# Two edges of one destination per lane: a graph layer's message sums on VectorE and TensorE

**Profiler page.** The page is one execution under the profiler, slowest core; times in us unless marked ns, Lnnn a source line. Parts: engine busy times, 40 slices in busy tenths (PEclk is TensorE's granted clock), DMA queues, the critical chain, the costliest instruction groups (busy, mean ns, idle before and its releaser), DMA issues.

```text
span 1683.5 us, 22720 instructions
## 1 busy us (share of the span) xinstructions
PE 1651.2 (98%) x7621; PEld 1345.5 (80%) x7621; DVE 1042.8 (62%) x1932; ACT 566.4 (34%) x923; POOL 854.7 (51%) x837
## 2 busy tenths in 40 slices
PE   8999999999899999999999999999999999999997
PEld 7888888887677777888888888878887878888886
DVE  6525401025676666577777773878888676566486
ACT  4221112112333333355455542545555442121100
POOL 0078777767777772365556541776777361000000
PEclk9999999999999999999999999999999999999999
DMA  6323332332121221767757545776867274435643
GB/s 239 117 52 96 96 101 54 96 111 88 39 89 39 89 83 53 246 186 230 238 170 229 172 133 177 210 238 195 250 176 249 84 289 163 150 119 177 245 163 113
DMA packets 114203, 254.30 MB, mean 151 GB/s; under 512 B 25173, under 2 KB 25548, under 8 KB 113958
## 3 DMA queue, kind: packets, MB, share of 16 engines
q0 software_dynamic: 41152, 93.95, 19.9%
q1 hardware_dynamic: 38982, 87.69, 15.3%
q10 hardware_dynamic: 33952, 71.20, 11.4%
HBM read 185.13 MB, written 77.80 MB: 156 GB/s over the span
## 4 chain that ended last, share of the span: by engine, by line
PE 95%; issue 2%; DVE 2%; ACT 1%; DMA 0%; another core or an unknown queue 0%; POOL 0%; DVEq 0%; SPq 0%; ACTq 0%; POOLq 0%
PE PG L672 63%; PE PM L696 10%; PE PG L790 6%; PE PG L764 6%; PE PG L855 5%; PE PM L683 3%; PE PM L750 1%; PE PM L773 1%; PE PM L654 0%; DMA WRAW<-in_L_gnn_weight_dram 0%; PE PM L734 0%; DVE WLO L1095 0%; ACT TALLY L935 0%; DVE DSTHOT L1239 0%; DVE WORK L1249 0%
## 5 line engine op out<-in xcount | busy, mean ns | idle before, releaser
L672 PE MATMUL PG<-WHI,XHI 128*128 128x512 f32 x1600 | 634.1, 396 | 2.1 <-DVE WLO L1095 2.1
L672 PE MATMUL PG<-WHI,XLO 128*128 128x512 f32 x1600 | 624.7, 390 | 0.0
L672 PE MATMUL PG<-WLO,XHI 128*128 128x512 f32 x1600 | 624.4, 390 | 0.0
L672 PEld LDWEIGHTS PG<-WHI,XHI 128*128 128x128 f32 x1600 | 301.0, 188 | 66.0 <-issue 1.7
L672 PEld LDWEIGHTS PG<-WHI,XLO 128*128 128x128 f32 x1600 | 300.7, 188 | 63.3
L672 PEld LDWEIGHTS PG<-WLO,XHI 128*128 128x128 f32 x1600 | 301.0, 188 | 60.4
L1095 DVE TENSOR_TENSOR WLO<-WRAW,WHI 128x512 fp32r<-128x512 f32 x176 | 121.4, 695 | 287.4 <-ACT WHI L897 261.5
L904 ACT ACTIVATE STAGE<-PG 128x512 f32<-128x512 f32 x200 | 118.9, 595 | 420.6 <-PE PG L672 402.7
L599 POOL DMA_INDIRECT WORK<-y,REC x176 | 192.5, 1094 | 129.9 <-DVE SPLO L1259 59.5
L599 POOL DMA_INDIRECT RAW<-y,REC x176 | 191.2, 1087 | 98.2 <-DVE SPLO L1259 60.3
L527 POOL DMA_INDIRECT records<-RREC,IDX x160 | 206.7, 1292 | 61.0 <-issue 43.7
(11 more groups left out here) (219 smaller groups left out, 1849.0 us busy)
## 6 DMA issues: line engine op xcount, KB each, us to landing
y<-STAGE ACTq DMA_DIRECT2D x200, 256.0 KB
WRAW<-in_L_gnn_weight_dram SPq DMA_DIRECT2D x30, 1024.0 KB
WORK<-y SPq DMA_DIRECT2D x15, 512.0 KB, 4.0
WRAW<-in_L_gnn_w_gate_dram SPq DMA_DIRECT2D x6, 1024.0 KB
WORK<-x SPq DMA_DIRECT2D x10, 512.0 KB, 4.8
WORK<-in_x_dram SPq DMA_DIRECT2D x9, 512.0 KB, 3.7
XROWS<-in_x_dram SPq DMA_DIRECT2D x9, 512.0 KB
out_dram<-WORK ACTq DMA_DIRECT2D x9, 512.0 KB, 5.2
```

Source lines behind the costliest of these rows:

```text
L672: last = pe.matmul(PG[:, bank, :], lhs[:, k, t * P:(t + 1) * P], rhs[:, j % 2, k, :], start=(k == 0 and n == 0), stop=(k == KT - 1 and n = ...
```

**Timings so far.**

| what | value |
|---|---|
| median of 3 runs (1673.19 to 1679.77) | 1678.6 us |
| the profiled execution's own time | 1685.24 us |
| its span | 1683.5 us |
| TensorE matmul busy | 1651.2 us, 98% |
| VectorE / ScalarE / GpSimd busy | 62% / 34% / 51% |
| TensorE in the chain of waits | 95% |
| granted TensorE clock, mean | 0.996 |

**Task.**

```python
msgs = x[src]
out = x @ root + bias
for r in range(8):
    mask = (edge_type == r)
    sums = segment_sum(msgs * mask[:, None], dst, num_segments=n)
    cnt = segment_sum(mask, dst, num_segments=n)
    out = out + (sums / maximum(cnt, 1.0)[:, None]) @ weight[r]
u = out
z = concatenate([u, x], axis=1) @ w_gate + b_gate
h = tanh(u) * z + x * (1.0 - z)
x = layernorm(x + h)
# then a convolution over the same edges: relu(A_norm @ (x @ W) + b), and another layer norm
```

**Change tried.** Records are sorted by exact destination. Two edges of one destination share a lane: the even one lies in tile 2p, the odd one in tile 2p+1, so a pair of tiles holds 128 lanes, and there are 92 pairs for 88. ScalarE scales the first row, VectorE scales and adds the second, the sum is split into high and low, and two matmuls are left per pair. The weight gather is gone: per chunk of 16 columns the sort looks up, with one-hot matmuls, an edge's start slot and its count, and writes 1/count into the record. The sort runs over 69 tiles of steps in place of 30, and the step numbers move. Four row slots (two buffers each) and four PSUM banks are used in turn.

```diff
-PAIR = 2 * P
-NPAIR = (E + NT * (PAIR - 1)) // PAIR
+NPAIR = (E // 2 + N // 2 + NT * (P - 1)) // P
+SLOTS = 4
-SETUP_STEP = 128
-COUNT_FROM, COUNT_TO = 133, 213
-RUN0_FROM, RUN0_TO = 226, 311
-RUN1_FROM, RUN1_TO = 325, 396
+SORT_TILES = PLACE_TILE + PLACE_TILES * CHUNKS
+SETUP_STEP = 149
+COUNT_FROM, COUNT_TO = 153, 230
+RUN0_FROM, RUN0_TO = 236, 313
+RUN1_FROM, RUN1_TO = 323, 397
 TURN_STEP = 398
-SUMS0_STEP, SUMS1_STEP = 220, 320
+SUMS0_STEP, SUMS1_STEP = 233, 321
...
+            def load_edge_rows(c):
+                pool.dma_start(EDGE_ROWS[:, :, :], edge_d[:, c * CHUNK * EPART:(c + 1) * CHUNK * EPART].partition_broadcast(P)).then_inc(edge_rows_in, 16)
...
-            for b in range(2):
-                scatter_half(0, b, True)
-            for i in range(1, turns):
+            for i in range(turns):
+                pool.wait_ge(pos_ready, i + 1)
+                if i + 1 < turns:
+                    load_edge_rows(i + 1)
                 for b in range(2):
-                    scatter_half(i, b, False)
+                    scatter_half(i, b, i == 0)
...
-            def weight_half(i, b, peeled):
...
                 for tile in range(ETILES):
-                    after(pool, msg_split, tile + run * ETILES - (ROWS - 1))
+                    pair = tile // 2 + run * NPAIR
+                    after(pool, msg_split if tile % 2 else pair_summed, pair - (SLOTS - 1))
                     pool.sem_inc(passed_pool, 1)
                     pool.indirect_dma_start(
-                        out=raw[tile % ROWS], out_offset=None, in_=y_d[0:(run + 1) * YROWS, :],
+                        out=raw[tile % (2 * SLOTS)], out_offset=None, in_=y_d[0:(run + 1) * YROWS, :],
...
-            def message_pair(pair, n, run):
+            def message_pair(pair, slot, run):
                 pair = pair + run * NPAIR
-                pe.wait_ge(pair_ready, pair * 2 + 2)
-                pe.wait_ge(msg_split, pair * 2 + 2)
-                pe.wait_ge(pair_added, pair - 1 + AHEAD)
-                for e in range(2):
-                    for a, part in enumerate((sp_hi, sp_lo)):
-                        last = pe.matmul(PM[:, n % 2, :], ONEHOT[:, n % 2, e, :], part[:, n % 2, e, :],
-                                         start=(e == 0 and a == 0), stop=(e == 1 and a == 1))
-                last.then_inc(pair_done, 1)
+                pe.wait_ge(pair_ready, pair + 1)
+                pe.wait_ge(msg_split, pair + 1)
+                after(pe, pair_added, pair + 1 - SLOTS)
+                pe.matmul(PM[:, slot, :], ONEHOT[:, slot, :], sp_hi[:, slot, :], start=True, stop=False)
+                pe.matmul(PM[:, slot, :], ONEHOT[:, slot, :], sp_lo[:, slot, :], start=False, stop=True).then_inc(pair_done, 1)
+            def histogram(c):
+                pe.wait_ge(chunk_ready, c + 1)
+                after(pe, hist_taken, c)
+                for e in range(CHUNK):
+                    hot = LOCHOT[0:EPART, c % 2, e, :]
+                    pe.matmul(PM[:, 2, e * NT:(e + 1) * NT], hot, GRPHOT[0:EPART, c % 2, e, :], start=True, stop=True)
+                    last = pe.matmul(PM[:, 3, 0:NKEY], hot, KEYHOT[0:EPART, c % 2, e, :],
+                                     start=(c == 0 and e == 0), stop=(c == CHUNKS - 1 and e == CHUNK - 1))
+                last.then_inc(chunk_done, 1)
+            def look_up(c):
+                pe.wait_ge(lanes_ready, c + 1)
+                for e in range(CHUNK):
+                    hot = LANEHOT[:, e, :]
+                    pe.matmul(PM[0:EPART, 0, e * 2 * NT:(e + 1) * 2 * NT], hot,
+                              START_16[:, e, :, :].rearrange("p a g -> p (a g)"), start=True, stop=True)
+                    for part in range(2):
+                        last = pe.matmul(PM[0:EPART, 1 + e // 6, e % 6 * NKEY:(e % 6 + 1) * NKEY], hot, COUNT_16[:, part, :],
+                                         start=(part == 0), stop=(part == 1))
+                last.then_inc(looked_up, 1)
...
-            def msg_high(pair, n, run):
...
+            def scale_row(pair, slot, run):
+                act.wait_ge(got[2 * slot], 16 * (run * NPAIR // SLOTS + pair // SLOTS + 1))
+                nc.scalar.activation(raw[2 * slot], raw[2 * slot], ACT.Copy,
+                                     scale=REC[:, 2 * pair, 1:2].bitcast(F32)).then_inc(row_scaled, 1)
+            def msg_high(pair, slot, run):
+                act.wait_ge(pair_summed, run * NPAIR + pair + 1)
+                after(act, pair_done, run * NPAIR + pair + 1 - SLOTS)
+                nc.scalar.activation(sp_hi[:, slot, :], raw[2 * slot + 1], ACT.Copy).then_inc(msg_hi, 1)
+            def message(pair, run):
+                if pair == 0:
+                    scale_row(0, 0, run)
+                if pair + 1 < NPAIR:
+                    scale_row(pair + 1, (pair + 1) % SLOTS, run)
+                msg_high(pair, pair % SLOTS, run)
...
-            def msg_low(pair, n, run):
...
+            def msg_sum(pair, slot, run):
+                dve.wait_ge(got[2 * slot + 1], 16 * (run * NPAIR // SLOTS + pair // SLOTS + 1))
+                dve.wait_ge(row_scaled, run * NPAIR + pair + 1)
+                V.scalar_tensor_tensor(raw[2 * slot + 1], raw[2 * slot + 1], REC[:, 2 * pair + 1, 1:2].bitcast(F32),
+                                       raw[2 * slot], ALU.mult, ALU.add).then_inc(pair_summed, 1)
+                V.tensor_scalar(ONEHOT[:, slot, :], IOTA[:, 0:P], REC[:, 2 * pair, 2:3].bitcast(F32), None,
+                                ALU.is_equal).then_inc(pair_ready, 1)
+            def msg_low(pair, slot, run):
+                dve.wait_ge(msg_hi, run * NPAIR + pair + 1)
+                V.tensor_tensor(sp_lo[:, slot, :], raw[2 * slot + 1], sp_hi[:, slot, :].bitcast(F32),
+                                ALU.subtract).then_inc(msg_split, 1)
+            def message_step(pair, run):
+                msg_sum(pair, pair % SLOTS, run)
+                if pair >= SLOTS - 1:
+                    msg_add(pair - (SLOTS - 1), pair - (SLOTS - 1), run)
+                msg_low(pair, pair % SLOTS, run)
...
```

More of the change, by code:

```diff
@@ L198, in gnn_resnorm_kernel @@
         PADREC = place("PADREC", [P, ETILES, 4], I32, "split_hi")
[L200 to L211, removed]
+        BEFORE = [place(f"BEFORE{b}", [P, CHUNKS, CHUNK, NT], F32, "work", b * 4 * ECOL * NT) for b in range(2)]
+        EDGE_IN = place("EDGE_IN", [EROWS, 3, 2 * EPART], I32, "work", 4 * ECOL * NT)
+        EDGE_F = place("EDGE_F", [EROWS, 3, 2 * EPART], F32, "work", 4 * ECOL * NT + 3 * KB)
@@ new lines, in gnn_resnorm_kernel, with field @@
+        EDGE_LOC = place("EDGE_LOC", [EROWS, 2 * EPART], I32, "work")
+        EDGE_16 = place("EDGE_16", [EROWS, 2, 2 * EPART], F16, "work", KB)
+        KEY_PART = place("KEY_PART", [EPART, CHUNK, NKEY], F32, "work", 4 * ECOL * NT)
+        GRP_PART = place("GRP_PART", [EPART, CHUNK, 2, NT], F32, "work", 4 * ECOL * NT + 4 * CHUNK * NKEY)
+        fields_at = 8 * ECOL * NT
+        def field(name, shape, dt):
+            nonlocal fields_at
+            t = place(name, shape, dt, "work", fields_at)
+            size = mybir.dt.size(dt)
+            for s in shape[1:]:
+                size *= s
+            fields_at += (size + 31) // 32 * 32
+            return t
@@ new lines, in gnn_resnorm_kernel @@
+        T_EDGE = field("T_EDGE", [EPART, 3, ECOL], I32)
+        T_SRC, T_DST, T_TYPE = T_EDGE[:, 0, :], T_EDGE[:, 1, :], T_EDGE[:, 2, :]
+        T_LOC = field("T_LOC", [EPART, ECOL], I32)
+        T_GRP = field("T_GRP", [EPART, ECOL], I32)
+        T_GRPF = field("T_GRPF", [EPART, ECOL], F32)
+        T_DST16 = field("T_DST16", [EPART, ECOL], F16)
+        CARRY = field("CARRY", [P, CHUNKS, NT], F32)
+        COUNT_I = field("COUNT_I", [P, 2, NKEY], I32)
+        COUNT_16 = field("COUNT_16", [P, 2, NKEY], F16)
@@ new lines, in gnn_resnorm_kernel @@
+        START_I = field("START_I", [P, CHUNK, NT], I32)
+        START_LOW = field("START_LOW", [P, CHUNK, NT], I32)
+        START_16 = field("START_16", [P, CHUNK, 2, NT], F16)
+        assert fields_at <= 20 * KB
+        EDGE_ROWS = place("EDGE_ROWS", [P, 2, CHUNK * EPART], F16, "work", 20 * KB)
+        fields_at = at["raw_w"] - at["work"]
+        EARLIER = field("EARLIER", [P, P], F32)
+        ONES = field("ONES", [P, P], F32)
+        LESS = field("LESS", [EPART, EPART], F16)
+        RANK = field("RANK", [EPART, CHUNK], F32)
@@ L271, in gnn_resnorm_kernel @@
         chunk_done = sem("chunk_done")
-        inv_ready = sem("inv_ready")
-        inv_out = sem("inv_out")
-        w_got = [sem(f"w_got{b}") for b in range(2)]
+        hist_taken = sem("hist_taken")
+        lanes_ready = sem("lanes_ready")
+        looked_up = sem("looked_up")
         deg_ready = sem("deg_ready")
@@ L285, in gnn_resnorm_kernel @@
         work_clear = sem("work_clear")
-        got = [sem(f"got{b}") for b in range(ROWS)]
+        got = [sem(f"got{b}") for b in range(2 * SLOTS)]
+        row_scaled = sem("row_scaled")
+        pair_summed = sem("pair_summed")
```

(156 more changed lines are left out.)

305 lines of the change are left out of this document (130 added, 175 removed).

**Forecast.** TensorE was taken to set the end, with 95% of the span; a gain of 44 us left after the added matmuls, then -44 + 26 + 20 + 5 = +7 us, gave 1686 us, between 1655 and 1716.

**Outcome.** Change in run time: +5.2%.

| | before | after |
|---|---|---|
| median, us | 1678.51 (10 runs) | 1763.5 (9 runs, 1759.31 to 1773.45) |
| after / before, 95% interval | | 1.0522, 1.05 to 1.0543 |
| span of the profiled execution, us | 1683.5 | 1761.3 |
| granted TensorE clock, mean | 0.996 | 0.971 |
| TensorE in the chain of waits | 95% | 73% |

The kernel is 5.2% slower, some 85 us by the medians and 78 us by the two traces. First the page after: its line of busy times, then its line of the chain's shares.

A forecast was written before the change was run, and what follows sets the result against it.

The forecast's parts named there:

- the side: Whole kernel: slower by over 0.5% at chance 0.47, against 0.28 for faster by over 0.5% and 0.25 for within it.
- Half of the message matmuls take off 76 us: Message loops, TensorE: 704 message matmuls become 368, which takes off 336 x 0.227 = 76 us.
- 640 small matmuls add up to 30 us: New sort, TensorE: 160 small matmuls for the histogram and 480 for the lookups add up to 30 us.
- The gathers set about 2.8 us a pair, 20 us lost: Message loops: GpSimd's two gathers with issue set about 2.8 us a pair; 184 x 0.11, about 20 us lost.
- The starts of the two runs cost 26 us: Starts of both message loops: fewer steps fill the wait for data, so TensorE idles some 16 us and another 10 us.
- Lookups and the later sort end cost 5 us: Sort: lookups and its later end may hold TensorE some 5 us.

**Why the prediction had the side right and the size wrong.**

The main cause: two gathers for each pair of tiles hold the message loops back, so that most of the work that the change took from TensorE turned into waiting, 65 us of it. With one gather per pair in place of two the ratio to the kernel before went from 1.0522 to 0.9971, and TensorE was busy for every microsecond of the loops. The second cause is a copy of the histogram's counts that stops TensorE in the sort; moved earlier, alone, it brought 1.0318, some 34 us.

**"Half of the message matmuls take off 76 us": right, and given back.** 704 became 368. TensorE's own work in the loops, by those 368 at 0.227 us and the 151 product steps at 2.72 us between them, is now 494 us for 583 before, and with one gather per pair the loops did take 250.4 + 241.5 = 492 us. With two they took 280.1 + 279.4 = 559.5 us: 65 us are lost to waiting.

**"640 small matmuls add up to 30 us": right.** The lookups of a chunk take 2.75 us, the histogram of a chunk 0.98 us at full clock for 0.58 before; for ten chunks that is 31 us more. Five of the ten histograms ran at half clock throughout and took 1.45 us each, which belongs to the sort's stalls.

**"The gathers set about 2.8 us a pair, 20 us lost": the right engine, and the step that failed.** The prediction took the time that GpSimd needs to issue two gathers as the time of a pair, and though it named the row buffers' smaller slack it gave waits for them no price. The floor was read right: 1.09 us busy and 0.30 us between two gathers, 2.8 us for two. Against the 2.70 us that TensorE needs (492 us over the 182 intervals between pairs), that is about the 20 us forecast. But the loops took 3.07 us a pair, so the term is 65 us. Seen from GpSimd, the other 45 us are its own waits: ahead of 37 of the gathers in the loops it waited, mostly until VectorE freed a row buffer, for 44 us beyond the usual 0.30 us. Seen from TensorE, it stood idle for about 45 us in the two loops, in 23 stops ahead of message matmuls of up to 4.0 us and a few shorter ones, and at granted clocks of 0.96 and 0.97 over 280 us each it lost another 19 us of full-speed work, since part of what followed a stop ran at 1.2 of 2.4 GHz.

What makes GpSimd wait is only partly known. Its six longest waits in the loops, 2.8 to 5.1 us, all end 2 to 4 us after VectorE or ScalarE had waited 4 to 6 us for a completion of TensorE that came late (below). One of them, in the timeline after the change (start, us, engine, line and operation, idle before and its releaser; L1399 adds a pair's sums from PSUM, L715 is a message matmul, L619 a gather):

```profile
1275.42 0.69 DVE L1399 TENSOR_TENSOR WORK<-WORK,PM 128x512 f32 x1 [5.37 <-remote]
...
1278.41 0.70 PE L715 MATMUL PM<-SPHI,ONEHOT 128*128 128x512 f32 x1 [3.96 <-issue]
...
1279.16 1.00 POOL L619 DMA_INDIRECT RAW<-y,REC  x1 [3.91 <-DVE WORK L1385]
```

Others follow rows that landed late. With half of the gathers left out these late completions went away together with the pace of the issue, so no run parts the two: that the number of gathers costs the loops these 65 us is shown, that 20 of them are the pace of the issue is an estimate from the durations above, and how the rest comes about stays open.

What the gathers move doesn't matter. With 1 KB per row in place of 2 the DMA engines' share of the loop fell from 0.68 to 0.41, GpSimd still took 1.09 us for a gather, and the ratio was 1.0483, its interval (1.0404 to 1.0563) around the change's. The Trainium skill, in "DMA: Bandwidth & Descriptors", section "SWDGE vs HWDGE vs iDMA", says that for such a DMA a core of GpSimd computes the descriptors in software. By that, an issue need not grow with the bytes of a row; the trace agrees, with 1091 ns for 1093.

Nor is it the starting point: with the loops moved six and four steps later, 27 us of TensorE's work left them, they took no less (283.1 + 283.6 us, on another chip), and the whole gained some 13 us, with intervals that touch.

**"The starts of the two runs cost 26 us": right in kind, somewhat less in size.** TensorE idled 12.1 and 5.6 us ahead of them, 16 and 10 us were forecast, and it ran at half clock after each, which is counted with the loops.

**"Lookups and the later sort end cost 5 us": the second step that failed, by looking in the wrong place.** At the lookups TensorE idled under 1 us. What was missed stands before them, in the histograms, whose waits the prediction put at nothing: the histogram of a chunk needs the PSUM bank that VectorE frees by a copy, and the change put that copy in the next tile's turn, behind a split that depends on a tile just ended. Seven waits of about 3 us make 20.0 us, and the granted clock was 0.83 over the 100 us around them. With the copy at the end of its own turn the waits went, the clock was 1.00 in the same stretch, and the steps behind it began 33 us earlier: 20 us of waits and some 13 us of clock. The Trainium skill, in "TensorE: Matmul & The Clock Gate", section "What's actually happening", puts it as "the default state is throttled, and activity releases the throttle"; the trace agrees, with 0.83 where TensorE had the waits and 1.00 where it hadn't. The diff showed the wait (a histogram that waits for the count of copies taken), but not where in VectorE's order the copy stands; that had to be read from the order of its program.

The sum, from the two traces: TensorE's work, counted at full speed, fell by 34 us (1614 for 1648), some 72 us less for messages, 31 more for small matmuls, 2 more for four count pairs and the rest elsewhere. Its idle time rose by 77 us (109 for 32), and what it did at half clock cost it 35 us more than before (38 for 3). Together that is +78 us, by which the spans differ. By places, about 65 us of it were lost in the loops, 33 in the sort and 18 at the starts, less 3.5 us that the count stage idles less. The stalls cost more than three times what the work saved, which is why the time left the range.

**What to carry to other kernels.**

Before taking work from the engine that sets the end, work out for the loop what the next engine needs per turn, issue gaps included: here 2.8 us of gather issue against 2.70 us left for TensorE, so TensorE could no longer run without a gap while the number of gathers stayed. Such a floor is a least time and not a forecast: the loops took 3.07 us. When an engine that ran without a gap begins to wait for another, count more than the difference of their rates, since stops can also cost granted clock (some 13 us beside 20 us of waits in the sort). Where a matmul waits for a bank to be emptied, look where the emptying stands in the other engine's program order, not how long it takes (0.32 us here).

**What the runs showed of the hardware that was not expected.**

An indirect gather of 128 rows occupies GpSimd for 1.02 us on the mean where it waits ahead of each (one gather per pair), and for 1.09 to 1.11 us in the loops after the change, with 0.30 us to the next, for rows of 1 KB and of 2 KB alike. The gathers of 1/count before the change, 4 bytes a row, took 1.08 us.

In some stretches in which GpSimd gathers, completions of TensorE reach the other engines late: in the loops after the change ScalarE up to 6.4 us and VectorE up to 9.4 us after the recorded end of the matmul. The profile calls the releaser of such a wait "remote". The waits of ScalarE and VectorE after the change, and then those of ScalarE before it (us in total, times, longest):

```profile
ACT STAGE L953 <- remote: 32.2, 10, 5.3
```

```profile
DVE WORK L1399 <- remote: 15.6, 3, 5.6
```

```profile
ACT TALLY L935 <- remote: 26.0, 8, 5.0
```

After the change all thirteen fall into the message loops. Before it all eight lie between 406 and 528 us, in the stage that counts edges, where GpSimd then gathered weights back to back (371 to 641 us); after the change that stage has no gathers, and no such wait. With one gather per pair there was none. But gathers back to back are not enough for it: in the second loop before the change GpSimd issued so in 150 of 168 intervals, and such waits came to 5 us. One of those after the change, in its timeline:

```profile
840.55 1.00 POOL L619 DMA_INDIRECT WORK<-y,REC  x1 [0.30 <-issue]
840.75 0.39 PE L716 MATMUL PM<-SPLO,ONEHOT 128*128 128x512 f32 x1
...
845.90 0.60 ACT L953 ACTIVATE STAGE<-PG 128x512 f32<-128x512 f32 x1 [5.27 <-remote]
```

The product that ScalarE evicts at 845.90 us ended, by its records, at 840.7 us. Why it was told of 5 us later no run here shows; neither halving the bytes nor spreading the weights' loads took these waits away (83.6 us in 17 of them on ScalarE with half the bytes, 95.6 us in 22 with the loads spread). How much of the loops' 65 us is theirs stays open.
